# VectorE sums the scale columns of three modulation chunks, x leads the one load queue, small vectors go to ScalarE's queue

## The chip, the cores and the metric

The kernel runs on all 8 cores of one Trainium2 chip as one program without communication between the cores. Each core computes half of the tokens of one of four batch entries; both cores of a batch entry compute the keys and values of all its 256 tokens. The metric is the device time of the slowest core in microseconds. Before the change it was 228.03 us, the median of 3 runs (227.53, 228.03 and 249.14).

## What is computed

Six modulation vectors come from one small product, and two blocks use them:

```python
mod = (silu(c) @ wmod).reshape(4, 6, 1, 512)          # sa, ca, ga, sb, cb, gb
h = layernorm(x) * (1 + ca) + sa                      # x: (4, 256, 512)
q, k = rms_norm(h @ Wq + bq, gq), rms_norm(h @ Wk + bk, gk)   # 32 heads of 128
v = h @ Wv + bv
x = x + clip(ga) * (softmax(q k' / sqrt(128)) v @ Wo + bo)
h = layernorm(x) * (1 + cb) + sb
x = x + clip(gb) * (h @ W.T + bias + sum of 8 weighted LoRA products)
```

The change touches only the start: `sa` (shift) and `ca` (scale), the layernorm of x, and the loads around them. Everything is float32; key and value products are made of three products of a high and a low part.

## The kernel before

Each core holds x as two tiles of 128 tokens by 512 (`x_sb`). The 512 features are four slices of 128 (KT = 4). The program is written by hand, one instruction list for each engine, and semaphores alone order them.

**Start.** TensorE first runs 20 warm-up matmuls on constants (L762). ScalarE and VectorE make silu(c), one column for each slice of c. `mod1_columns(i)` (L742) makes the shift and the scale of feature slice i. It has as stationary operand one 128 x 128 block of `mod_w1` (slice k of the sum, shift or scale columns) and as moving operand the column of silu(c), repeated 128 times. Four such matmuls add up the shift, four the scale, so a chunk is 8 matmuls; the trace shows each float32 matmul as two records. `modulation1(i)` on VectorE (L474) copies one column of each result to `mod1` and adds 1 to the scale. Meanwhile VectorE makes mean and variance of x (L460, L463), one over the root with a Newton step, and the normalised `xn` (L471). TensorE transposes `xn` (L769) after the chunks 0 and 1, and makes chunks 2 and 3 after that. `affine(k)` on ScalarE (L318) applies shift and scale to transposed slice k, giving `h`.

**Queries and keys.** The heads are worked in 16 pairs. I call the matmuls of pair p "qp" and "kp". The order on TensorE is q0, k0, q1, k1, q2, k2 and so on. q0 and k0 use `h` and the weights as they are (L752, L783). From k1 on, keys are three products of high and low parts (L757): ScalarE rounds the weights to the high part (`hi_head` L313 for the two heads of pair 1, `hi_w` L309 for a whole pair), VectorE takes the difference as low part (`lo_head` L492, `lo_w` L487), and TensorE waits for it (`w_lo_done`). ScalarE squares each query (`square_q`, L329) and key (`square_k`, L336) for the root mean square. Its list there is: the four `affine`, then a wait for `small_in`, `square_q(0)`, `hi_head(2)`, `square_k(0)`, `hi_head(3)`, `square_q(1)`, `hi_w(2)`. VectorE's list after the four `modulation1` and `split_h` is: a wait for `small_in`, the gain product, `gain_q(0)` (L518), `bias_k(0)` (L508), `lo_head(2)`, `lo_head(3)`, and so on. `small_in` reaches 32 when both `vec` (the five head vectors) and `lora_col` (one number for each of 128 partitions) have landed.

**Loads.** SyncE issues all loads but x, in one queue: c, the four modulation chunks of 512 KB, q0's weights (512 KB), k0's by head (2 x 256 KB), `vec`, q1's, k1's by head, `lora_col`, q2's, k2's. There are six slots for weight pairs; from the seventh load on (q3's) each waits until a slot is free. ScalarE issues the two halves of x (L298), 256 KB each, as the first of its own queue.

**Rest.** 16 pairs later the value products start, interleaved with scores, softmax, transposes and the output projection over 32 heads; then the second layernorm, the feed-forward product and the store. In this part each step waits for an earlier step of the same kernel and not for the clock time at which it began.

Of the kernel before, what the change touches and what calls it, by code (L numbers as in the profile page):

```python
# [14 lines left out]
P = 128  # L15
KT = D // P
HALVES = NCORES // B
OWN = S // HALVES
TT = S // P
# [45 lines left out]
def after(eng, sem, n):  # L65
    if n > 0:
        eng.wait_ge(sem, n)


def adaln_block(nc, x, c_col, wmod_early, wmod_late, wk, wq, wv, wo, vecs, rows, w_ffn, lora_a_t, lora_b_t, lora_w, out):  # L70
    ctx = ExitStack()
    with ctx:
# [3 lines left out]
        def sem(name):  # L76
            return ctx.enter_context(nc.semaphore(name))
# [12 lines left out]
        x_sb = sb("x_sb", [P, TT, D])  # L90
        early = sb("early", [P, 4 * D])
        work = sb("work", [P, 8 * S])
# [38 lines left out]
        acc_k, acc_q = early[:, 2 * D:3 * D], early[:, 3 * D:4 * D]  # L131
        mod_acc = early[:, :].rearrange("p (m d) -> p m d", m=4)
        squared_k = [work[:, i * 2 * S:(i + 1) * 2 * S] for i in range(2)]
        squared_q = [work[:, (2 + i) * 2 * S:(3 + i) * 2 * S] for i in range(2)]
# [33 lines left out]
        var_ready, root_ready, xn_ready = sem("var_ready"), sem("root_ready"), sem("xn_ready")  # L168
        mod1_mm, mod1_ready, xT_mm, h_ready, h_hi, h_lo = (
            sem("mod1_mm"), sem("mod1_ready"), sem("xT_mm"), sem("h_ready"), sem("h_hi"), sem("h_lo"))  # L170
        w_hi_done, w_lo_done = sem("w_hi_done"), sem("w_lo_done")
# [36 lines left out]
        def _(sp):  # L208
            def load_mod1(i):
                sp.dma_start(mod_w1[:, i], wmod_early[i]).then_inc(mod1_in[i], 16)  # L210
# [33 lines left out]

            sp.dma_start(c_sb[:, :], c_col).then_inc(c_in, 16)
            load_mod1(0)
            load_mod1(1)
# [3 lines left out]
            load_stream(1)  # L251
            sp.dma_start(vec[:, :, :], vecs).then_inc(small_in, 16)
            load_stream(2)
            load_stream(3)
            sp.dma_start(lora_col[:, 0:1], lora_w).then_inc(small_in, 16)
            for i in range(4, STREAM):
# [39 lines left out]
        def _(act):  # L296
            for t in range(TT):
                act.dma_start(x_sb[:, t, :], x[t * P:(t + 1) * P, :]).then_inc(x_in[t], 16)  # L298
            act.wait_ge(const_ready, 1)
# [136 lines left out]
        def _(dve):  # L436
# [37 lines left out]
            def modulation1(i):  # L474
                dve.wait_ge(mod1_mm, i + 1)
                nc.vector.tensor_copy(mod1[:, 0, i:i + 1], mod_bank[i % 2][:, 0:1]).then_inc(mod1_ready, 1)
                nc.vector.tensor_scalar(mod1[:, 1, i:i + 1], mod_bank[i % 2][:, P:P + 1], 1.0, None, ALU.add).then_inc(mod1_ready, 1)
# [12 lines left out]
            def lo_head(n):  # L490
                dve.wait_ge(w_hi_done, n - 1)
                nc.vector.tensor_tensor(lo_pair[:, 1, n % 2], raw_pair[:, SLOT["k", 1], n % 2], hi_pair[:, 1, n % 2].bitcast(F32),  # L492
                                        ALU.subtract).then_inc(w_lo_done, 1)

            for i in range(KT):
                modulation1(i)
            for k in range(KT):
# [241 lines left out]
        def _(pe):  # L739
            mm = nc.tensor.matmul  # L740

            def mod1_columns(i):  # L742
                pe.wait_ge(mod1_in[i], 16)
                after(pe, mod1_ready, 2 * (i - 2) + 2)
                for m in range(2):
                    for k in range(KT):
                        last = mm(mod_bank[i % 2][:, m * P:(m + 1) * P], mod_w1[:, i, k, m * P:(m + 1) * P],
                                  silu[:, 2, k:k + 1].to_broadcast([P, P]), start=k == 0, stop=k == KT - 1)
                last.then_inc(mod1_mm, 1)

# [13 lines left out]
            mod1_columns(0)  # L764
            mod1_columns(1)
            pe.wait_ge(xn_ready, TT)
            for k in range(KT):
                for t in range(TT):
                    last = nc.tensor.transpose(xT_bank[k // 2][:, (k % 2) * S + t * P:(k % 2) * S + (t + 1) * P],  # L769
                                               xn[:, t, k * P:(k + 1) * P], ident[:])  # L770
            last.then_inc(xT_mm, 1)
            mod1_columns(2)
            mod1_columns(3)
# [245 lines left out]
```

## Time and profile before

| | |
|---|---|
| median of 3 runs | 228.03 us |
| profiled execution | 227.54 us |
| its span on the slowest core | 225.8 us (core 0) |
| spans of all cores | 223.4 to 225.8 us |
| TensorE busy | 216.2 us, 96% of the span, 1366 records |
| VectorE busy | 146.4 us, 65% |
| ScalarE busy | 110.8 us, 49% |
| chain that ended last | TensorE 83%, loads 6% (all of it `lora_col`), VectorE 3%, SyncE's queue 3% |
| bytes | 42.55 MB read by each core |

The span runs from the first to the last instruction of one core. The time of an execution is a little longer than the longest span. The chain is followed back from the last instruction, at each step to what released it; a piece of it in which a load stands means that the instruction behind it could only start once that load had landed. "Busy" of TensorE counts modelled ends, so two neighbouring groups overlap by some tenths of a microsecond.

### The profile page before, as it was taken

The numbers are of one execution on the slowest core, as the hardware profiler recorded it, in microseconds if no ns is written. First come the engines' busy times: TensorE is split into PE (matmuls) and PEld (weight loads), VectorE is DVE, ScalarE is ACT, GpSimd is POOL, SyncE is SP. The second block draws the span as 40 slices with busy tenths as digits, with TensorE's granted clock in tenths as the row PEclk, the third lists the DMA queues.
The fourth block names the chain that finished last, engine by engine and source line by source line (L and its number), as shares of the span: only waits on it lengthen the run. The fifth ranks groups of instructions, "written<-read, shape, count | busy, mean of one in ns | idle before, by whom it ended". The sixth has DMA issues, their size and how long they took to land.

```text
span 225.8 us, 3998 instructions; the slowest of 8 cores (223.4 to 225.8 us)
## 1 busy us (share of the span) xinstructions
PE 216.2 (96%) x1366; PEld 185.5 (82%) x1366; DVE 146.4 (65%) x384; ACT 110.8 (49%) x253; POOL 0.9 (0%) x8
## 2 busy tenths in 40 slices
PE   7999899999999999995999999999999999989985
PEld 7999899999999999984877776776777777766865
DVE  1325866787695879744476757865868877665561
ACT  5022545545453355443485655755557665435520
POOL 1000000000000000000000000000000000000000
PEclk9999999999999999979999999999999999999999
DMA  5989878998996991194114599977755913314101
GB/s 94 329 293 293 303 237 265 321 265 253 332 282 200 283 339 34 25 288 154 46 44 148 154 204 356 291 211 238 226 185 142 303 68 96 91 49 101 41 0 46
DMA packets 17011, 43.07 MB, mean 191 GB/s; under 512 B 2144, under 2 KB 2656, under 8 KB 16352
## 3 DMA queue, kind: packets, MB, share of 16 engines
q1 hardware_dynamic: 16704, 42.30, 62.5%
q10 hardware_dynamic: 288, 0.52, 0.9%
q8 instruction: 11, 0.18, 0.4%
q14 instruction: 8, 0.07, 0.1%
HBM read 42.55 MB, written 0.26 MB: 190 GB/s over the span
## 4 chain that ended last, share of the span: by engine, by line
PE 83%; DMA 6%; DVE 3%; SPq 3%; ACT 1%; issue 1%; ACTq 0%; DVEq 0%
PE bank L821 20%; PE bank L757 19%; PE bank L752 11%; PE bank L857 10%; DMA lora_col<-lora_w 6%; PE bank L828 6%; PE bank L849 6%; PE bank L839 3%; PE bank L948 2%; PE bank L892 1%; SPq L226 1%; PE bank L864 1%; SPq L210 1%; PE bank L873 1%; PE bank L881 1%
## 5 line engine op out<-in xcount | busy, mean ns | idle before, releaser
L821 PE MATMUL bank<-w_hi,hcat 128*128 128x512 f32 x128 | 46.4, 444 | 2.5 <-DVE v L599 2.5
L757 PE MATMUL bank<-hcat,w_hi 128*128 128x256 f32 x240 | 44.8, 287 | 0.9 <-DVE w_lo L492 0.9
L757 PEld LDWEIGHTS bank<-hcat,w_hi 128*128 128x128 f32 x240 | 37.2, 191 | 1.1 <-issue 1.1
L757 PE MATMUL bank<-hcat,w_lo 128*128 128x256 f32 x120 | 33.9, 283 | 0.0
L752 PE MATMUL bank<-h,w_raw 128*128 128x128 f32 x256 | 31.2, 275 | 0.0
L821 PEld LDWEIGHTS bank<-w_hi,hcat 128*128 128x128 f32 x128 | 24.4, 194 | 7.6 <-issue 2.9
L752 PEld LDWEIGHTS bank<-h,w_raw 128*128 128x128 f32 x256 | 30.1, 192 | 0.1
L857 PE MATMUL bank<-wo_raw,oT 128*128 128x512 f32 x58 | 29.7, 594 | 0.0
L585 DVE CUSTOM_DVE_ANT_0 work<-bank,rk 128x256 f32<-128x256 f32 x32 | 13.6, 424 | 21.0 <-PE bank L828 18.3
L821 PE MATMUL bank<-w_lo,hcat 128*128 128x512 f32 x64 | 25.7, 402 | 0.0
L391 ACT ACTIVATE work<-bank 128x256 f32<-128x256 f32 x32 | 12.3, 383 | 27.2 <-PE bank L839 27.2
L385 ACT ACTIVATE work<-work,negmax,rms 128x256 f32<-128x256 f32 x32 | 19.2, 600 | 8.9 <-DVE negmax L588 8.7
L757 PEld LDWEIGHTS bank<-hcat,w_lo 128*128 128x128 f32 x120 | 22.9, 191 | 0.0
L839 PEld LDWEIGHTS bank<-ident,work 128*128 128x128 f32 x64 | 8.7, 142 | 16.8 <-issue 11.5
L309 ACT ACTIVATE w_hi<-w_raw 128x1024 fp32r<-128x1024 f32 x14 | 14.8, 1058 | 15.1 <-issue 15.1
L534 DVE TENSOR_TENSOR w_lo<-wv_raw,w_hi 128x512 fp32r<-128x512 f32 x32 | 21.8, 685 | 0.4 <-ACT w_hi L345 0.4
L849 PEld LDWEIGHTS bank<-work,v 128*128 128x128 f32 x128 | 19.0, 190 | 2.9 <-issue 0.6
L487 DVE TENSOR_TENSOR w_lo<-w_raw,w_hi 128x1024 fp32r<-128x1024 f32 x14 | 17.1, 1223 | 4.7 <-ACT w_hi L309 4.7
L849 PE MATMUL bank<-work,v 128*128 128x128 f32 x128 | 19.5, 275 | 0.2 <-ACT oT L397 0.2
L345 ACT ACTIVATE w_hi<-wv_raw 128x512 fp32r<-128x512 f32 x32 | 19.5, 623 | 0.0
L828 PE MATMUL bank<-kT,qT 128*128 128x256 f32 x64 | 18.9, 380 | 0.0
L336 ACT ACTIVATE work<-kT 128x512 f32<-128x512 f32 x15 | 9.4, 626 | 16.0 <-DVE kT L510 16.0
(132 smaller groups left out, 274.6 us busy)
## 6 DMA issues: line engine op xcount, KB each, us to landing
w_raw<-wq SPq DMA_DIRECT2D x16, 512.0 KB, 6.0
wv_raw<-wv SPq DMA_DIRECT2D x32, 256.0 KB, 6.6
wo_raw<-wo SPq DMA_DIRECT2D x32, 256.0 KB, 4.0
w_raw<-wk SPq DMA_DIRECT2D x14, 512.0 KB, 6.6
w_raw<-wmod_late SPq DMA_DIRECT2D x4, 1024.0 KB, 7.8
wv_raw<-wmod_early SPq DMA_DIRECT2D x4, 512.0 KB, 8.8
w_raw<-wk SPq DMA_DIRECT2D x4, 256.0 KB, 13.3
w_raw<-w_ffn SPq DMA_DIRECT2D x1, 1024.0 KB, 10.0
```

Of the source, the lines that this page charges most:

```text
L309: nc.scalar.activation(hi_pair[:, p % SPLIT], raw_pair[:, SLOT["k", p]], ACT.Copy).then_inc(w_hi_done, 2)
L345: nc.scalar.activation(hi_chunk[:, c % WV_SLOTS], raw_chunk[:, c % WV_SLOTS], ACT.Copy).then_inc(wv_hi, 1)
L385: nc.scalar.activation(prob[n % PROBS], scaled[n % 2], ACT.Exp, scale=rms[:, 4, 0:1], bias=negmax[:, n % 2:n % 2 + 1], accum_out=rowsum[:, ...
L487: nc.vector.tensor_tensor(lo_pair[:, p % SPLIT], raw_pair[:, SLOT["k", p]], hi_pair[:, p % SPLIT].bitcast(F32), ALU.subtract).then_inc(w_l ...
L534: nc.vector.tensor_tensor(lo_chunk[:, s], raw_chunk[:, s], hi_chunk[:, s].bitcast(F32), ALU.subtract).then_inc(wv_lo, 1)
L752: return mm(q_place(n), raw_pair[:, SLOT["q", n // 2], n % 2, k, :], h[:, k, 0:OWN], start=k == 0, stop=k == KT - 1)
L757: last = mm(k_place(n), lhs[:, s, n % 2, k, :], hcat[:, k, rhs], start=k == 0 and i == 0, stop=k == KT - 1 and i == 2)
L821: last = mm(v_bank[t][:, :], hcat[:, k, lhs], rhs[:, s], start=k == 0 and i == 0, stop=k == KT - 1 and i == 2)
L828: mm(s_bank[n % 2][:, 0:S], qT[:, n], kT[:, n], start=True, stop=True).then_inc(s_mm, 1)
L839: last = nc.tensor.transpose(t_bank[n % 2][:, k * P:(k + 1) * P], prob[n % PROBS][:, k * P:(k + 1) * P], ident[:])
L849: last = mm(o_place(n), v[:, n // HPG, k, n % HPG * HD:(n % HPG + 1) * HD], pT[n % 2][:, k, :], start=k == 0, stop=k == TT - 1)
L857: mm(sum_bank[:, :], oT[:, n % 2], wo_raw[:, n % WO_RAW], start=n == 0, stop=n == GATED_WO - 1).then_inc(wo_mm, 1)
```

## The change

x is now issued first behind c on SyncE's queue, and `vec` and `lora_col` are issued by ScalarE in x's place. TensorE transposes `xn` directly after chunk 0. For chunks 1 to 3 the shift half stays as it was. For the scale half VectorE (`weigh_scale`) multiplies each of the four weight blocks with its column of silu(c) and adds them up into one 128 x 128 tile, in one of two buffers in `work`; TensorE then needs a single matmul with that tile and a tile of ones. VectorE does the sum for chunk i + 1 ahead of `modulation1(i)`. Chunk 0 is unchanged.

```diff
+        scale_acc = [work[:, i * P:(i + 1) * P] for i in range(2)]
...
             sp.dma_start(c_sb[:, :], c_col).then_inc(c_in, 16)
+            for t in range(TT):
+                sp.dma_start(x_sb[:, t, :], x[t * P:(t + 1) * P, :]).then_inc(x_in[t], 16)
             load_mod1(0)
...
             load_stream(1)
-            sp.dma_start(vec[:, :, :], vecs).then_inc(small_in, 16)
             load_stream(2)
             load_stream(3)
-            sp.dma_start(lora_col[:, 0:1], lora_w).then_inc(small_in, 16)
...
         def _(act):
-            for t in range(TT):
-                act.dma_start(x_sb[:, t, :], x[t * P:(t + 1) * P, :]).then_inc(x_in[t], 16)
+            act.dma_start(vec[:, :, :], vecs).then_inc(small_in, 16)
+            act.dma_start(lora_col[:, 0:1], lora_w).then_inc(small_in, 16)
...
+            def weigh_scale(i, k):
+
+                acc, tile = scale_acc[i % 2], mod_w1[:, i, k, P:2 * P]
+                if k == 0:
+                    dve.wait_ge(mod1_in[i], 16)
+                    after(dve, mod1_mm, i - 1 if i > 2 else 0)
+                    ins = nc.vector.tensor_scalar(acc, tile, silu[:, 2, 0:1], None, ALU.mult)
+                else:
+                    dve.wait_ge(mod1_weighed, KT * (i - 1) + k)
+                    ins = nc.vector.scalar_tensor_tensor(out=acc, in0=tile, scalar=silu[:, 2, k:k + 1], in1=acc, op0=ALU.mult, op1=ALU.add)
+                ins.then_inc(mod1_weighed, 1)
+
             for i in range(KT):
+                if i + 1 < KT:
+                    for k in range(KT):
+                        weigh_scale(i + 1, k)
                 modulation1(i)
...
-                for m in range(2):
+                for m in range(2 if i == 0 else 1):
                     for k in range(KT):
                         last = mm(mod_bank[i % 2][:, m * P:(m + 1) * P], mod_w1[:, i, k, m * P:(m + 1) * P],
                                   silu[:, 2, k:k + 1].to_broadcast([P, P]), start=k == 0, stop=k == KT - 1)
+                if i:
+                    pe.wait_ge(mod1_weighed, KT * i)
+                    last = mm(mod_bank[i % 2][:, P:2 * P], scale_acc[i % 2], ones[:], start=True, stop=True)
                 last.then_inc(mod1_mm, 1)
...
             mod1_columns(0)
-            mod1_columns(1)
             pe.wait_ge(xn_ready, TT)
...
             last.then_inc(xT_mm, 1)
+            mod1_columns(1)
             mod1_columns(2)
```

## Rows read from the trace of the kernel before

**Rows 1.** spans and mean granted TensorE clock of the cores.
```profile
core 0: 225.8 us, clock 0.992
core 1: 225.2 us, clock 0.992
...
core 6: 223.4 us, clock 1.000
```

**Rows 2.** chain of waits in order of time, core 0: start us, us, what.
```profile
7.89 14.01 DMA lora_col<-lora_w
...
98.02 4.44 PE bank L821 x12
```

**Rows 3.** instructions in order of time, core 0, TensorE: start us, us, instruction.
```profile
8.56 3.81 PE L747 MATMUL bank<-silu,wv_raw 128*128 128x128 f32 x32
...
12.21 1.09 PE L769 MATMUL bank<-ident,early 128*128 128x128 f32 x8
...
13.14 3.74 PE L747 MATMUL bank<-silu,wv_raw 128*128 128x128 f32 x32
...
16.72 1.95 PE L752 MATMUL bank<-h,w_raw 128*128 128x128 f32 x16
...
24.84 0.47 PE L757 MATMUL bank<-hcat,w_hi 128*128 128x256 f32 x2 [0.94 <-DVE w_lo L492]
...
29.50 0.48 PE L757 MATMUL bank<-hcat,w_hi 128*128 128x256 f32 x2
```

**Rows 4.** the same view, core 0, VectorE and ScalarE.
```profile
8.64 0.69 DVE L460 BATCH_NORM_STATS2 stats<-x_sb 128x6 f32<-128x512 f32 x1 [4.05 <-DMA x_sb<-x]
...
15.45 0.56 ACT L318 ACTIVATE h<-bank,mod 128x256 f32<-128x256 f32 x1 [1.09 <-DVE mod L477]
...
21.93 0.62 ACT L329 ACTIVATE early<-bank,vec 128x128 f32<-128x128 f32 x2 [4.12 <-DMA lora_col<-lora_w]
...
22.44 0.63 ACT L313 ACTIVATE w_hi<-w_raw 128x512 fp32r<-128x512 f32 x1
...
23.23 0.87 DVE L508 TENSOR_SCALAR kT<-bank,vec 128x256 f32<-128x256 f32 x2
...
24.01 0.68 DVE L492 TENSOR_TENSOR w_lo<-w_raw,w_hi 128x512 fp32r<-128x512 f32 x1
...
25.73 1.06 ACT L309 ACTIVATE w_hi<-w_raw 128x1024 fp32r<-128x1024 f32 x1
...
26.89 1.23 DVE L487 TENSOR_TENSOR w_lo<-w_raw,w_hi 128x1024 fp32r<-128x1024 f32 x1 [0.24 <-ACT w_hi L309]
```

**Rows 5.** loads, core 0: issues of the four chunks, then time to landing.
```profile
L210 SPq DMA_DIRECT2D wv_raw<-wmod_early x4: 423/428/443, 1.2 to 2.6; - x4
...
wv_raw<-wmod_early SPq DMA_DIRECT2D x1, 512.0 KB, 11.3
w_raw<-wq SPq DMA_DIRECT2D x1, 512.0 KB, 12.2
...
9.80 0.97 SPq L228 DMA_DIRECT2D w_raw<-wk  x1
...
w_raw<-wk SPq DMA_DIRECT2D x1, 512.0 KB, 15.8
```

**Rows 6.** instructions in order of time, core 1, around k2.
```profile
26.03 1.06 ACT L309 ACTIVATE w_hi<-w_raw 128x1024 fp32r<-128x1024 f32 x1 [1.42 <-DMA w_raw<-wk]
...
28.48 0.50 PE L757 MATMUL bank<-hcat,w_hi 128*128 128x256 f32 x2
```

**Rows 7.** groups by line and shape, VectorE: count, busy us, mean ns.
```profile
L607 DVE SCALAR_TENSOR_TENSOR early<-w_raw,silu,early 128x512 f32<-128x512 f32 x12 | 9.0, 746 | 0.0
...
L574 DVE TENSOR_SCALAR diag<-ident,rms 128x128 f32<-128x128 f32 x2 | 0.5, 282 | 0.0
```

**Rows 8.** stretches of 2 us, core 0; last columns: clock, DMA share, GB/s.
```profile
18.00:20.00 2.00, 2.00 (x13) 1.84 (x13) 1.69 (x6) 0.00 (x0) 0.00 (x0) 1.00 0.80 204
20.00:22.00 2.00, 2.00 (x11) 1.75 (x10) 0.08 (x1) 0.07 (x1) 0.00 (x0) 1.00 1.27 360
```

More of the change, by code:

```diff
@@ L168, in adaln_block @@
         var_ready, root_ready, xn_ready = sem("var_ready"), sem("root_ready"), sem("xn_ready")
-        mod1_mm, mod1_ready, xT_mm, h_ready, h_hi, h_lo = (
-            sem("mod1_mm"), sem("mod1_ready"), sem("xT_mm"), sem("h_ready"), sem("h_hi"), sem("h_lo"))
+        mod1_weighed, mod1_mm, mod1_ready, xT_mm, h_ready, h_hi, h_lo = (
+            sem("mod1_weighed"), sem("mod1_mm"), sem("mod1_ready"), sem("xT_mm"), sem("h_ready"), sem("h_hi"), sem("h_lo"))
         w_hi_done, w_lo_done = sem("w_hi_done"), sem("w_lo_done")
```

## The prediction

> **What bounds the kernel now.** I read the cores first, then the chain of waits, then TensorE's order of time from 0 to 30 us, then the landings of the loads that it runs into. The slowest cores differ by half a microsecond [rows 1], so more than one must gain. The chain is TensorE for 83% of its length (the table above), and the one large foreign piece is the load of `lora_col`: issued at 7.89, landed at 21.90 [rows 2]. From the second key pair on, all that follows is paced by TensorE or by hand-overs relative to it, so the change is worth what it moves the start of the third key pair, k2, which stands at 29.50 [rows 3]. From that point to the end core 0 takes 196.3 us, and core 1, where k2 starts at 28.48 [rows 6], takes 196.7. In both cases that includes a clock dip (below).
>
> Ahead of k2, TensorE has no hole but one: 0.94 us before k1, for w_lo [rows 3]. Behind that hole stands a row of waits: ScalarE's square of q0 and the split of k1 (L313) only start after `lora_col`, at 21.93 and 22.44, and VectorE's w_lo follows at 24.01 [rows 4]. The loads are close behind TensorE: modulation chunk 3 was issued at 2.6 and took 11.3, so it landed at 13.9; q0's weights were issued right behind it (about 3.0) and took 12.2, so 15.3; k2's were issued at 9.80 and took 15.8, so 25.6 [rows 5]. ScalarE began to split k2 at 25.73 [rows 4], which leaves no slack there.
>
> **The change, part by part** (core 0's clock, the profiled execution of 227.54 us with its span of 225.8, so 1.74 lie around the span; the median of the three runs is 228.03, 0.5 above).
>
> *TensorE's records.* A modulation chunk is 8 matmuls, 16 records; two chunks take 13.14 to 16.72, 0.112 each [rows 3]. Chunks 1 to 3 drop the 8 records of the scale half and gain 2: 3 x 6 x 0.112 = 2.0 us less. Chunk 0 ends halfway between 8.56 and 12.21, at 10.4, and the transposes, 0.93, come next, if `xn` is there.
>
> *x on the one queue.* The second half of x reached VectorE at 8.64 [rows 4], `xn` was done by 12.2. It must come 1.8 earlier to be ready at 10.4. Bounds: as now (8.6), or right behind the first half (about 4). Ahead of 2 MB of modulation weights I take about 6, so no wait. With the upper bound the transposes start at 12.2 and q0 at 12.21 + 0.93 + 3 x 1.12 = 16.5. SyncE issues two x loads ahead of the modulation loads (0.43 each by [rows 5]) and two small ones fewer; the modulation loads queue behind x's bytes anyway, and k2's issue is 16 us ahead of its landing, so issue time costs nothing. SyncE's next load, q3's (it waits for q0's matmuls to free the slot), is issued 1.2 earlier, behind k2's in the same queue, and TensorE wants it only 2.9 us after k2 starts. ScalarE's queue gives up two issues for two, ahead of its Exp for SiLU; the warm-up matmuls cover it up to 8.56. Half a microsecond more would still lie 4 us ahead of that.
>
> *VectorE's sums.* Per chunk a 128x128 tensor_scalar, 0.282, and three scalar_tensor_tensor. The trace has that only at 512 columns, 0.746 [rows 7]; the ends are therefore 0.28 and 0.75 each. I take 0.30, near the row of the same width, and allow 0.1 for the hand-overs of the chain: 1.3 us a chunk; ends 1.2 and 2.6. Chunk 1 is summed from its landing near 10.0 to 11.3, before TensorE wants it at 12.2. Behind each sum on VectorE stand the two copies of the chunk before, and behind them ScalarE's affine and TensorE's bank: chunk 0's copy slips to 11.4, harmless. Chunk 3 lands at 13.9: sums until 15.2, TensorE's closing matmul until 15.45, copies until 15.9, affine (0.56 [rows 4]) until 16.5, while q0 needs that slice 12 records after its start. q0's weights are there at 15.3. So q0 starts at 15.5, 1.2 earlier than 16.72. The DMA takes back 0.9 of the 2.0.
>
> *The small vectors early.* The wait for `small_in` goes. What is late next: k1's own weights. They stand ahead of `lora_col` in the queue, so they land by 21.9; head 0 has 256 KB and a small load behind it, 0.7 us at 360 GB/s, so about 21.1. ScalarE splits head 2 until 21.7; VectorE, after the key bias (0.87) that follows k0, has w_lo (0.69) at 22.4 [rows 4]. TensorE had 7.18 from q0 to the end of q1 (16.72 to 24.84 less 0.94 [rows 3]), so it arrives at k1 at 15.5 + 7.2 = 22.7. The hole closes; k1 is 2.1 earlier.
>
> *k2.* TensorE's route: 22.7 + 4.66 (24.84 to 29.50) = 27.4. The weights' route: 25.6, then 1.06 on ScalarE and 1.23 on VectorE with their hand-overs, as now from 25.73 to 28.12 [rows 4], and the matmul at 28.2. On core 1 these are already the same today: ScalarE idle 1.42 for the load, the split at 26.03, k2 at 28.48 [rows 6]. So core 1 gains only what the load gains, and the slowest core is set by whichever straggler is last. What speeds the load up: `lora_col` is 128 rows of 4 bytes. Around its slot, 18 to 20, the queue moved 204 GB/s, against 360 in the next stretch [rows 8]: up to 2 x 156/360 = 0.9 us, and 80 KB of `vec` at 360 is 0.2 more, both moved to a time when the DMA starts up. Between 0 and 1.1 I take 0.7, nearer the upper end, as the slump stands just there.
>
> *Sum.* Core 0: max(27.4, 28.2 - 0.7) = 27.5, 2.0 less, span 223.8. Core 1: 28.48 - 0.7 = 27.8, span 224.5. Plus 1.74: 226.2.
>
> A rule bears on this last term. The Trainium skill's HBM Reference (Specifications) says that the two cores of a pair share one stack's bandwidth, some 358 GB/s each. By that rule bytes set the landing, and the change leaves them alone. That is the second rival.
>
> **The rivals.**
> 1. *TensorE's route on every core.* The loads gain over 1 us and k2 starts at 27.4 or a little under: 27.2 + 196.7 + 1.74 = 225.6, and 224.9 where q0's weights come earlier too. For: on core 0 the two routes lie only 0.8 apart, and the slump is large enough. Against: cores 0 and 1 both began the split near 26, so one late load among eight cores is the rule.
> 2. *The load lands as now.* Core 1 keeps 28.48. A straggler of 25.9 on any core gives 225.2 + 1.74 = 226.9. For: bytes are the same. Against: the slump of [rows 8].
> 3. *Slower.* x had its own queue beside the modulation's. If two queues moved more at once than one does, everything from chunk 0 on lands later: 0.5 MB at 300 GB/s, between the two stretches of [rows 8], is 1.7 us. On core 1 this passes straight to k2: 225.2 + 1.7 + 1.74 = 228.6. It decides once k2's weights land over 0.6 later than 25.9 (what lies between 226.9 and 227.54), and then at VectorE's split (L487), not at TensorE's modulation. Against: stretches with one queue reached 360 [rows 8]. The Trainium skill's DMA: Bandwidth & Descriptors (Issuing engines are not separate DMA queues) says that both queues run on the same 16 engines, which speaks against it as well.
> 4. *The clock.* At 98.02 twelve records took 4.44 [rows 2], in a dip that core 6 didn't have (clock 1.000, span 223.4 [rows 1]); it costs about 1.6. The new front has short holes before chunk 3. A dip there would give back up to 1.6: 227.8. If instead the late dip missed every core: 224.6. Both need all or the worst of eight cores to change.
> 5. *The change does nothing* because `small_in` wasn't last: excluded on core 0 by the hole.
>
> **How the numbers follow.** Forecast 226.2, chance 0.45 (225.8 to 226.6). Rival 1: 0.25. Rival 2: 0.15. Rival 3: 0.10. Rival 4: 0.05. The range 224.9 to 227.7 leaves out most of rival 3 and half of rival 4 and, with the costlier VectorE bound (chunk 3's sums until 16.5, q0 at 16.8, k2 at 16.8 + 7.2 + 4.7 = 28.7), holds the rest; rival 1's fastest end is its low end. The whole effect is 0.8%, and about 2% is what a measurement of this kernel can tell from no change. Faster by 2% would need 223.0, past every case but two that come together: 0.03. Slower by 2%, 232, has no mechanism here beyond the front's loads all slipping: 0.03. Within: 0.94.
>
> **What would show it.** L747 with 40 records in place of 64; the transposes near 10.4; q0 near 15.5; no ScalarE idle on `lora_col` before L329; no hole before k1; k2's first matmul near 27.5 to 27.8 on the slowest core, with ScalarE's L309 idle on the DMA. Wrong, if k2 starts later than 28.5 (rival 3), or if chunk 3's closing matmul waits past 16.7 (VectorE's sums mis-sized), or if the 196.5 us behind k2 don't stay.

## The result, and the profile after

The changed kernel took 228.32 us, the median of 22 runs (226.7 to 255.91), against 229.56 of the kernel before, also 22 runs: ratio 0.9951 (0.9929 to 0.9974). The direction was forecast, and so, nearly, was the step: 1.34 us below the profiled execution, 0.6%, against 0.5% measured. The level was not: 226.2 was forecast, and 228.32 lies above the range's end of 227.7. Two things are behind that, and neither stands in my sum as it should. The front (up to k2) was mis-sized in three terms that partly cancel. And the slowest core is mostly picked by clock dips (stretches in which TensorE is granted half its clock) late in the kernel, of which the execution that my sum was made against had few. The ratios leave out a few disturbed runs (hence 255.91), and four experiments, e8 to e11, have none, since every core of their chip ran at a lowered granted clock; of them only what lies before q0 is read.

The spans of the cores after the change (to be read beside [rows 1]):

```profile
core 0: 224.7 us, clock 0.992
core 1: 224.5 us, clock 0.992
core 2: 225.6 us, clock 0.992
core 3: 224.4 us, clock 0.991
core 4: 224.0 us, clock 0.992
core 5: 225.6 us, clock 0.992
core 6: 226.7 us, clock 0.984
core 7: 223.9 us, clock 0.992
```

Core 6 is the slowest, 226.7, at the lowest clock. In order of time, its instructions in the front and one late in the kernel (start us, us, instruction; in brackets the wait before it and what ended it), then the issue of the four chunks and the time to landing of chunk 0's load, then stretches of the same core (from:to, length, busy us of TensorE, weight loads, VectorE, ScalarE, GpSimd; the granted clock is the third column from the end):

```profile
9.17 2.02 PE L763 MATMUL bank<-silu,wv_raw 128*128 128x128 f32 x16 [1.36 <-DMA wv_raw<-wmod_early]
...
22.52 0.63 ACT L314 ACTIVATE w_hi<-w_raw 128x512 fp32r<-128x512 f32 x1 [3.96 <-DMA w_raw<-wk]
...
24.02 0.48 PE L776 MATMUL bank<-hcat,w_hi 128*128 128x256 f32 x2 [0.94 <-DVE w_lo L493]
...
28.68 0.48 PE L776 MATMUL bank<-hcat,w_hi 128*128 128x256 f32 x2
...
106.02 0.70 PE L840 MATMUL bank<-w_hi,hcat 128*128 128x512 f32 x2 [2.54 <-DVE v L615]
...
2.10 2.66 SPq L211 DMA_DIRECT2D wv_raw<-wmod_early  x4
...
wv_raw<-wmod_early SPq DMA_DIRECT2D x1, 512.0 KB, 6.9
...
93.00:97.00 4.00, 4.00 (x31) 3.77 (x29) 1.33 (x3) 0.14 (x2) 0.00 (x0) 0.97 0.70 209
97.00:100.40 3.40, 3.40 (x11) 2.78 (x11) 2.04 (x11) 2.68 (x5) 0.00 (x0) 0.53 0.95 202
103.90:107.30 3.40, 1.28 (x5) 1.15 (x6) 1.54 (x5) 1.37 (x5) 0.00 (x0) 0.96 0.09 35
107.30:110.70 3.40, 3.40 (x10) 2.60 (x10) 1.19 (x4) 0.00 (x0) 0.00 (x0) 0.54 0.00 0
```

The transposes and the sums take the matmuls away that they should, and k2 starts at 28.68. But chunk 0's load was issued at 2.10 and landed 6.9 later, at 9.0; TensorE waited 1.36 for it and started at 9.17, where [rows 3] has 8.56 without a wait. The wait for `lora_col` is gone [rows 4]. ScalarE now waits 3.96 for k1's weights themselves, until 22.52, where the prediction had them land at about 21.1, and the hole before k1, 0.94, is as long as that of [rows 3]. From k2 to the end this core takes 198.0 us, not 196.5, since it meets two dips. The clock fell near 97, during the one-column matmuls of the sums of squares (97.00 to 100.40 at 0.53, though TensorE's busy time fills the 4.00 us before it). It fell again near 107, just behind TensorE's wait of 2.54 for the copy of v (from 103.90 to 107.30 it was busy for 1.28 of 3.40).

The second reading is core 0, the front alone (TensorE in order of time, then two stretches):

```profile
10.31 2.67 PE L763 MATMUL bank<-silu,wv_raw 128*128 128x128 f32 x16 [2.48 <-DMA wv_raw<-wmod_early]
...
12.78 1.91 PE L787 MATMUL bank<-ident,early 128*128 128x128 f32 x8
...
14.48 1.26 PE L763 MATMUL bank<-silu,wv_raw 128*128 128x128 f32 x8
...
18.04 1.95 PE L771 MATMUL bank<-h,w_raw 128*128 128x128 f32 x16
...
29.75 0.48 PE L776 MATMUL bank<-hcat,w_hi 128*128 128x256 f32 x2
...
8.00:11.50 3.50, 1.19 (x10) 1.22 (x11) 1.89 (x8) 0.00 (x0) 0.00 (x0) 1.00 0.98 287
11.70:15.10 3.40, 3.40 (x19) 3.40 (x18) 2.55 (x10) 0.37 (x1) 0.00 (x0) 0.53 0.99 373
```

Here chunk 0 landed at 10.2. TensorE stood idle 2.48, then the clock fell: the end of chunk 0 and the transposes ran at half clock (12.78 to 14.48 for eight transposes that take 0.93 in [rows 3]). q0 started at 18.04, 1.3 later than before, and k2 at 29.75. This was the fourth rival's place, on one core of eight. It then had no late dip and ended at 224.7, in the middle of the field. The Trainium skill's TensorE: Matmul & The Clock Gate (HAM oscillation) describes waits for loads that put a matmul kernel back to the low clock. The trace agrees on core 0, with 0.53 in the stretch that follows the hole; cores 3 and 6 waited 1.87 and 1.36 at the same place and kept their clock there.

Averaged over the eight cores of each profiled execution (my means of the same instructions in each core's order of time; "lands" is the start of the issue plus the time to landing; q0, k1 and k2 are starts):

| us | chunk 0 lands | chunk 0 starts | chunk 3 lands | q0 starts | k1 starts | k2 starts | k2's weights land |
|---|---|---|---|---|---|---|---|
| before | 7.9 | 8.5 | 13.0 | 16.6 | 24.2 | 28.9 | 24.4 |
| changed | 9.1 | 9.2 | 14.1 | 16.3 | 23.5 | 28.2 | 24.6 |

So TensorE gained 1.0 between chunk 0 and q0 (7.1 after 8.1), 0.4 between q0 and k1, and lost 0.7 at the start. k2 moved 0.66 us in this pair of executions.

### The profile page after: what moved, and what is told of

Read it like the earlier page. It is cut to its first block, busy times and chain, and to the rows that moved or that the text cites. A ratio compares the mean times of both kernels' runs of the same rounds, so it can differ in the third digit from the quotient of the medians.

```text
span 226.7 us, 3975 instructions; the slowest of 8 cores (223.9 to 226.7 us)
## 1 busy us (share of the span) xinstructions
PE 215.6 (95%) x1348; PEld 183.9 (81%) x1348; DVE 149.8 (66%) x396; ACT 110.4 (49%) x253; POOL 0.9 (0%) x8
## 4 chain that ended last, share of the span: by engine, by line
PE 82%; DMA 8%; DVE 3%; SPq 3%; issue 1%; ACT 1%; DVEq 0%; ACTq 0%
PE bank L840 21%; PE bank L776 19%; PE bank L771 11%; PE bank L876 10%; DMA w_raw<-wk 7%; PE bank L847 6%; PE bank L868 6%; PE bank L858 3%; PE bank L967 2%; PE bank L911 1%; DMA wo_raw<-wo 1%; SPq L211 1%; PE bank L892 1%; PE bank L900 1%; SPq L227 1%
## 5 line engine op out<-in xcount | busy, mean ns | idle before, releaser
L840 PE MATMUL bank<-w_hi,hcat 128*128 128x512 f32 x128 | 47.2, 451 | 2.5 <-DVE v L615 2.5
L840 PEld LDWEIGHTS bank<-w_hi,hcat 128*128 128x128 f32 x128 | 25.1, 200 | 7.8 <-issue 2.9
L876 PE MATMUL bank<-wo_raw,oT 128*128 128x512 f32 x58 | 29.7, 594 | 0.0
L601 DVE CUSTOM_DVE_ANT_0 work<-bank,rk 128x256 f32<-128x256 f32 x32 | 13.5, 423 | 21.5 <-PE bank L847 19.0
L392 ACT ACTIVATE work<-bank 128x256 f32<-128x256 f32 x32 | 12.3, 383 | 28.6 <-PE bank L858 28.5
L840 PE MATMUL bank<-w_lo,hcat 128*128 128x512 f32 x64 | 26.2, 409 | 0.0
L310 ACT ACTIVATE w_hi<-w_raw 128x1024 fp32r<-128x1024 f32 x14 | 14.8, 1058 | 17.7 <-issue 16.7
L776 PEld LDWEIGHTS bank<-hcat,w_lo 128*128 128x128 f32 x120 | 22.9, 191 | 0.0
L847 PE MATMUL bank<-kT,qT 128*128 128x256 f32 x64 | 19.4, 388 | 0.0
L337 ACT ACTIVATE work<-kT 128x512 f32<-128x512 f32 x15 | 9.4, 627 | 15.6 <-DVE kT L526 15.6
## 6 DMA issues: line engine op xcount, KB each, us to landing
w_raw<-wk SPq DMA_DIRECT2D x4, 256.0 KB, 13.3
```

The lines of the kernel that those rows point to most:

```text
L310: nc.scalar.activation(hi_pair[:, p % SPLIT], raw_pair[:, SLOT["k", p]], ACT.Copy).then_inc(w_hi_done, 2)
L776: last = mm(k_place(n), lhs[:, s, n % 2, k, :], hcat[:, k, rhs], start=k == 0 and i == 0, stop=k == KT - 1 and i == 2)
L840: last = mm(v_bank[t][:, :], hcat[:, k, lhs], rhs[:, s], start=k == 0 and i == 0, stop=k == KT - 1 and i == 2)
L847: mm(s_bank[n % 2][:, 0:S], qT[:, n], kT[:, n], start=True, stop=True).then_inc(s_mm, 1)
L876: mm(sum_bank[:, :], oT[:, n % 2], wo_raw[:, n % WO_RAW], start=n == 0, stop=n == GATED_WO - 1).then_inc(wo_mm, 1)
```

## The experiments

**The parts, one by one** (one chip, base 230.43 us). e1 has the sums and the new place of the transposes with the loads as before. e2 only moves `vec` and `lora_col`, behind x on ScalarE's queue. e3 only moves x. e4 is the changed kernel with x back on ScalarE's queue.

```diff
# e4, against the changed kernel
-            for t in range(TT):
-                sp.dma_start(x_sb[:, t, :], x[t * P:(t + 1) * P, :]).then_inc(x_in[t], 16)
             load_mod1(0)
...
+            for t in range(TT):
+                act.dma_start(x_sb[:, t, :], x[t * P:(t + 1) * P, :]).then_inc(x_in[t], 16)
             act.dma_start(vec[:, :, :], vecs).then_inc(small_in, 16)
# e1, as e4, and vec and lora_col back too
             load_stream(1)
+            sp.dma_start(vec[:, :, :], vecs).then_inc(small_in, 16)
             load_stream(2)
             load_stream(3)
+            sp.dma_start(lora_col[:, 0:1], lora_w).then_inc(small_in, 16)
...
-            act.dma_start(vec[:, :, :], vecs).then_inc(small_in, 16)
-            act.dma_start(lora_col[:, 0:1], lora_w).then_inc(small_in, 16)
# e2, against the kernel before
             load_stream(1)
-            sp.dma_start(vec[:, :, :], vecs).then_inc(small_in, 16)
             load_stream(2)
             load_stream(3)
-            sp.dma_start(lora_col[:, 0:1], lora_w).then_inc(small_in, 16)
...
         def _(act):
             for t in range(TT):
                 act.dma_start(x_sb[:, t, :], x[t * P:(t + 1) * P, :]).then_inc(x_in[t], 16)
+            act.dma_start(vec[:, :, :], vecs).then_inc(small_in, 16)
+            act.dma_start(lora_col[:, 0:1], lora_w).then_inc(small_in, 16)
# e3, against the kernel before
             sp.dma_start(c_sb[:, :], c_col).then_inc(c_in, 16)
+            for t in range(TT):
+                sp.dma_start(x_sb[:, t, :], x[t * P:(t + 1) * P, :]).then_inc(x_in[t], 16)
             load_mod1(0)
...
-            for t in range(TT):
-                act.dma_start(x_sb[:, t, :], x[t * P:(t + 1) * P, :]).then_inc(x_in[t], 16)
```

e1: 

> Only VectorE's sums and the transposes next to chunk 0; all loads as before. Theory (x ahead of chunk 0 on one queue costs the front what the sums win): chunk 0's matmuls start at the end of the warm-up on every core (8.1 to 8.9), but xn is only ready near 10.2 to 12.2, so the transposes wait up to 1.8; k1 still waits for lora_col as before (k1 near 24 to 24.8), so k2 gains nothing: ratio 1.000 +- 0.002. Rival (the sums are the real gain and the loads give nothing): k2 1 us earlier, ratio 0.996.

Measured: 1.0007 (0.9971 to 1.0043). e2: 

> Only vec and lora_col on ScalarE's queue, behind x; compute and order as before. Theory: the hole before k1 closes (0.2 to 1.0 on five of eight cores), TensorE runs without a hole from 8.5 to k2 at 28.3 to 28.6, mean k2 0.4 to 0.5 earlier than before, ratio 0.997 to 0.998. Rival (the whole measured gain, 0.995, comes from this part): k2 0.7 or more earlier, ratio 0.995. Rival 2 (k2's weights set k2): ratio 1.000.

Measured: 1.0002 (0.9965 to 1.0039). e3: 

> Only x ahead of chunk 0 on SyncE's queue; vec and lora_col stay there, compute and order as before. Theory: chunk 0 lands 0.5 to 2 us later, TensorE waits for it on most cores (start 8.2 to 10.3), so q0, k1 and k2 are later by 0.3 to 1.0 and now and then a clock dip follows the hole in the front; ratio 1.002 to 1.006. Rival (one queue moves as much as two and k1, k2 hang on later loads only): ratio 1.000.

Measured: 1.0072 (1.0034 to 1.0110). e4: 

> The changed kernel with x back on ScalarE's queue, ahead of vec and lora_col. Theory: chunk 0 starts at 8.1 to 8.9 on every core, no dip in the front; transposes wait for xn until 10.2 to 12.2, q0 near 14.5 to 16.5; k2 at 27.0 to 28.2, mean 27.6, against 28.2 in the changed kernel; ratio to the kernel before 0.992 to 0.994. Rival (k2's weights bound k2 whatever leads the queue): k2 as in the changed kernel, ratio 0.995.

Measured: 0.9983 (0.9947 to 1.0019).

| us, mean of 8 cores | chunk 0 lands | chunk 0 starts | chunk 3 lands | q0 | k1 | k2 | k2's weights land |
|---|---|---|---|---|---|---|---|
| e1, sums (loads as before) | 8.2 | 8.6 | 13.4 | 16.7 | 24.6 | 29.4 | 25.6 |
| e2, small vectors | 8.4 | 8.7 | 14.7 | 17.3 | 24.4 | 29.1 | 25.7 |
| e3, x first | 8.9 | 9.0 | 14.2 | 17.3 | 25.0 | 29.7 | 25.5 |
| e4, sums and small vectors | 8.3 | 8.8 | 14.2 | 17.2 | 24.3 | 28.9 | 24.9 |

One row each, e1 on its core 3 and e3 on its core 0 (TensorE in order of time):

```profile
12.00 1.09 PE L787 MATMUL bank<-ident,early 128*128 128x128 f32 x8 [1.64 <-DVE early L472]
```
```profile
9.58 3.81 PE L747 MATMUL bank<-silu,wv_raw 128*128 128x128 f32 x32 [1.67 <-DMA wv_raw<-wmod_early]
```

In e1 the sums win nothing because the transposes stand before chunk 1 and wait 1.64 for `xn`. In e3, the only part that is slower on its own, chunk 0 is waited for. With the small vectors alone early, chunk 3 lands at 14.7, against 13.4 in e1, which has the loads of before, and k2's weights come no earlier (25.7 against 25.6). That the small loads hold up the weights behind them is the nearest reading; e10 below doesn't fit it. My term for k2's weights, 0.7 earlier, is contradicted. In e2 no core has a hole before k1 any more, but q0 starts 0.6 later than in e1. e4's transposes wait for `xn` again; with the vectors early it is 0.3 ahead of e1 at k1 and 0.5 at k2, but k2, at 28.9, is far from the 27.6 that I expected. Neither the sums (e1) nor the small vectors (e2) give the 0.5% alone; e4's interval reaches down to 0.9947, so by its time it can't be told from the whole. That the early x is what lets the sums save TensorE's time is argued from e1's wait for `xn`; f12 below gets as far without it.

**Chunk 0 ahead of x** (second chip, base 229.15; the kernel before is profiled there too, as b0).

```diff
# e5, against the changed kernel
+            load_mod1(0)
             for t in range(TT):
                 sp.dma_start(x_sb[:, t, :], x[t * P:(t + 1) * P, :]).then_inc(x_in[t], 16)
-            load_mod1(0)
```

b0: 

> The kernel before, profiled on this chip, as the base of the others' front. Theory: k1 held by lora_col on most cores, k2's first matmul near 29.0 to 29.5 on the mean of the cores, spans 223 to 224 without a clock dip after 90 us, 225 to 226 with one, 227 with two. Rival (the front sets the slowest core): spans follow k2 and not the dips.

Measured: k2 at 28.7 on the mean, spans 223.4 (clock 1.000), and 224.1 to 226.5 on the seven cores with a dip. e5: 

> The changed kernel with modulation chunk 0 ahead of x on SyncE's queue, x ahead of chunks 1 to 3. Theory (whatever is second of these two is what TensorE waits for): chunk 0 lands by 7, its matmuls start at the end of the warm-up, 7.8 to 8.9; x lands near 8.5 to 9 instead of 6 to 7, xn near 12, so the transposes wait 1.3 to 1.8 and q0 stands near 16.5, k2 within 0.3 of the changed kernel on the mean; ratio 0.995 to 0.998. Rival (chunk 0's late landing alone costs the change its gain): k2 0.7 earlier than in the changed kernel, ratio 0.991 to 0.993.

Measured: 1.0116 (1.0076 to 1.0156), the worst of all, and worse than either theory. Chunk 0 landed at 6.5, which helps nobody, x at 8.9; on core 1:

```profile
12.79 1.97 PE L787 MATMUL bank<-ident,early 128*128 128x128 f32 x8 [2.80 <-DVE early L472]
...
18.45 1.95 PE L771 MATMUL bank<-h,w_raw 128*128 128x128 f32 x16
...
12.50:15.90 3.40, 3.11 (x16) 3.11 (x17) 2.87 (x11) 0.57 (x1) 0.00 (x0) 0.53 1.01 301
```

TensorE stands idle 2.80 for `xn`, the clock falls, and q0 starts at 18.45. Seven of eight cores waited 1.96 to 2.80 there; five of the eight fell to half clock between 12 and 14. I had priced the wait and not the dip behind it.

**The late dips.** Their two places are the twelve one-column matmuls (24 records) for the sums of squares and the 2.5 us in which TensorE waits for a copy of v.

```diff
# e6, against the changed kernel
-                    last = mm(rms_bank[:, i:i + 1], block, ones[:, 0:1], start=j == 0, stop=j == len(blocks) - 1)
+                    last = mm(rms_bank[:, i * P:(i + 1) * P], block, ones[:], start=j == 0, stop=j == len(blocks) - 1)
...
-            nc.vector.tensor_scalar(rms[:, 0], rms_bank[:, 0:TT + 1], 1.0 / INNER, RMS_EPS, ALU.mult, ALU.add).then_inc(rms_var, 1)
+            nc.vector.tensor_scalar(rms[:, 0], rms_bank[:, 0:(TT + 1) * P].rearrange("p (i n) -> p i n", n=P)[:, :, 0], 1.0 / INNER, RMS_EPS, ALU.mult, ALU.add).then_inc(rms_var, 1)
# e7, as e6, and
             values(3)
+            for i in range(10):
+                mm(bank[4][:, 0:P], ones[:], ident[:], start=True, stop=True)
             values(4)
```

e6: 

> The changed kernel; the 12 matmuls of the sums of squares near 95 us take 128 columns of ones in place of 1 (same results, TensorE's time there bounded by the weight loads, so at most 0.3 longer). Theory (the slowest core is the one with most clock dips, and the dip at 97 to 99 follows on the stretch of one-column matmuls): no core dips at 96 to 102, those at 105 to 108 stay; ratio to the kernel before 0.989 to 0.992. Rival (the dip follows on something else before it): dips as before, ratio 0.995 to 0.997.

Measured: 0.9944 (0.9915 to 0.9972). e7: 

> As the last one, and 10 idle matmuls on constants between values(3) and values(4), where TensorE sits idle 2.5 us for the copy of v. Theory: 20 records of 0.11 are 2.2 us, inside the hole; no dip at 105 to 108 either, every core spans 222 to 223.5, ratio 0.981 to 0.986. Rival (the dips are not what separates the cores): ratio as the changed kernel's, 0.995, or above it if the filling pushes values(4) back.

Measured: 0.9864 (0.9843 to 0.9886). Stretches of core 3 in both, first e6, then e7:

```profile
97.00:100.40 3.40, 3.40 (x22) 2.97 (x21) 1.61 (x10) 2.01 (x4) 0.00 (x0) 1.00 0.96 272
102.60:106.00 3.40, 0.85 (x4) 0.65 (x4) 1.97 (x8) 1.76 (x5) 0.00 (x0) 0.96 0.61 231
106.00:109.40 3.40, 3.40 (x10) 2.67 (x9) 0.73 (x4) 0.00 (x0) 0.00 (x0) 0.54 0.00 0
```
```profile
97.00:100.40 3.40, 3.40 (x18) 2.86 (x17) 2.34 (x12) 2.42 (x5) 0.00 (x0) 1.00 0.93 295
102.60:106.00 3.40, 3.08 (x15) 2.43 (x14) 1.54 (x7) 0.00 (x0) 0.00 (x0) 1.00 0.02 9
106.00:109.40 3.40, 3.40 (x22) 2.95 (x21) 1.94 (x7) 2.52 (x7) 0.00 (x0) 1.00 0.33 77
```

In e6 no core falls at 96 to 102 any more, and the place at 105 to 108 stays: four of eight cores have it (one fell at 59.2 besides, cause unknown). In e7 no core falls between 90 and 110, and the one below clock 1.000 is a core with a dip in the front at 11.5, behind a wait of 2.24 for chunk 0. e6 alone missed its expected 0.989 to 0.992: while one place is left, some core of eight still meets it.

**The change with the late dips out** (third chip, base 229.28). f7 is e7 again, f9 is the kernel before with e7's two edits, f11 is f7 with `vec` and `lora_col` back in their old places, f12 takes a part of the change: sums for chunks 2 and 3 alone, the transposes, x and `vec` where they were, and `lora_col` behind a later stream load, with its own semaphore, for which VectorE waits only where it first needs the scaled column.

```diff
# f11, against f7
             load_stream(1)
+            sp.dma_start(vec[:, :, :], vecs).then_inc(small_in, 16)
             load_stream(2)
             load_stream(3)
+            sp.dma_start(lora_col[:, 0:1], lora_w).then_inc(small_in, 16)
...
-            act.dma_start(vec[:, :, :], vecs).then_inc(small_in, 16)
-            act.dma_start(lora_col[:, 0:1], lora_w).then_inc(small_in, 16)
# f12, beside e7's edits, against the kernel before
-            sp.dma_start(lora_col[:, 0:1], lora_w).then_inc(small_in, 16)
             for i in range(4, STREAM):
                 load_stream(i)
+                if i == 6:
+                    sp.dma_start(lora_col[:, 0:1], lora_w).then_inc(lora_w_in, 16)
...
+            modulation1(0)
+            modulation1(1)
+            for i in (2, 3):
+                for k in range(KT):
+                    weigh_scale(i, k)
+            modulation1(2)
+            modulation1(3)
...
-                for m in range(2):
+                for m in range(2 if i < 2 else 1):
```

f7: 

> The changed kernel with the wide sums and the filled hole, again. Theory: ratio to the kernel before 0.985 to 0.988, k2 near 28.2 on the mean of the cores, no dip between 90 and 110.

Measured: 0.9879 (0.9850 to 0.9908). f9: 

> The kernel before with the same two edits. Theory (the change's own effect is what it moves k2, 0.55 to 0.65 us): ratio 0.989 to 0.991, k2 near 28.8. Rival (the change's 0.995 came from fewer dips in its runs): same as f7, 0.985 to 0.988. Rival 2 (more than k2 is gained): 0.993 or above.

Measured: 0.9925 (0.9894 to 0.9955). f11: 

> f7 with vec and lora_col back in SyncE's queue. Theory: chunk 3 and q0's weights land 0.6 earlier than in f7 (13.6 and 14.9), q0 starts 0.5 earlier, then a hole of 1.0 to 1.7 ahead of k1 for lora_col, k1 at 24.0 to 24.6, k2 at 28.8 to 29.2: ratio 0.989 to 0.991. Rival (the early small loads take back all that they give): ratio as f7's.

Measured: 0.9965 (0.9940 to 0.9991). f12: 

> Both clock edits; x on ScalarE's queue as before, vec in its old place, lora_col behind q3's weights on its own semaphore, chunks 0 and 1 whole on TensorE with the transposes behind them as before, VectorE's sums for chunks 2 and 3 alone. Theory (x on its own queue brings the stream 0.5 to 1 us earlier; two sums fit where TensorE would otherwise run matmuls; no wait for lora_col): chunk 0 starts at 8.3 without a wait, transposes at 12 without a wait, q0 near 15.2, k1 near 22.5 without a hole, k2 at 27.0 to 27.6: ratio 0.981 to 0.984. Rival (the stream, not TensorE's records, sets q0): q0 at 16, k2 as in f7, ratio as f7's.

Measured: 0.9878 (0.9851 to 0.9904).

| us, mean of 8 cores | chunk 0 lands | chunk 0 starts | chunk 3 lands | q0 | k1 | k2 | k2's weights land |
|---|---|---|---|---|---|---|---|
| f9, before | 8.0 | 8.4 | 13.3 | 16.4 | 24.1 | 28.8 | 24.1 |
| f7, changed | 9.1 | 9.3 | 14.2 | 16.3 | 23.7 | 28.3 | 24.9 |
| f11, small vectors back | 8.7 | 8.9 | 13.5 | 15.5 | 24.5 | 29.3 | 24.8 |
| f12 | 8.1 | 8.4 | 13.3 | 15.8 | 22.9 | 27.7 | 24.6 |

The medians of the dies' spans, first f7, then f9:

```profile
die 0 (median of its cores): 223.5 us, clock 1.000
die 1 (median of its cores): 223.7 us, clock 1.000
```
```profile
die 0 (median of its cores): 223.7 us, clock 1.000
die 1 (median of its cores): 224.3 us, clock 1.000
```

All sixteen cores have clock 0.999 or 1.000. The rest between f7 and f9, 0.9879 against 0.9925, is what the change is worth, about 0.5%, the same as with the dips in. The two intervals nearly touch; the spans of the cores say it more sharply. In the six executions of f7 that its ratio counts the mean span of the eight cores is 222.8 to 223.5 us (223.2 over all), in the four of f9 224.0 to 224.4 (224.2 over all). So at equal clock the change is worth 1.0 us, and the rival that it won by meeting fewer dips is out. The profiled pair alone shows less: there the mean spans differ by 0.5 us, as do the starts of k2 (28.8 and 28.3). f11 shows what the small vectors are for (core 4, ScalarE's square, then k1):

```profile
22.01 0.62 ACT L330 ACTIVATE early<-bank,vec 128x128 f32<-128x128 f32 x2 [5.26 <-DMA lora_col<-lora_w]
...
24.93 0.47 PE L776 MATMUL bank<-hcat,w_hi 128*128 128x256 f32 x2 [2.07 <-DVE w_lo L493]
```

Without them x and the sums bring q0 to 15.5 for nothing: ScalarE waits for `lora_col` until 22.01, and k1 has a hole of 2.07. With them early, chunk 3 lands 0.8 later and q0 starts 0.8 later, but k2 starts 1.0 earlier: the removed wait is the larger of the two. f11's 0.9965 is also poorer than the 0.989 to 0.991 that I expected, and than f9's 0.9925, the kernel with no part of the change. Its mean spans are 224.5 to 225.2. A part of that is the clock: in 7 of its 12 executions some core shows a dip, and in the profiled one core 1 fell at 24.0, in a hole of 2.61 before k1. f12 has both (core 0, TensorE):

```profile
7.83 3.81 PE L766 MATMUL bank<-silu,wv_raw 128*128 128x128 f32 x32
...
11.48 1.09 PE L791 MATMUL bank<-ident,early 128*128 128x128 f32 x8
...
15.20 1.95 PE L774 MATMUL bank<-h,w_raw 128*128 128x128 f32 x16
...
22.27 0.47 PE L779 MATMUL bank<-hcat,w_hi 128*128 128x256 f32 x2
...
26.91 0.48 PE L779 MATMUL bank<-hcat,w_hi 128*128 128x256 f32 x2
```

No wait from the warm-up to k2, which starts at 26.91 here and at 27.7 on the mean, 0.6 ahead of f7. Its time is nevertheless f7's, where 0.981 to 0.984 was expected: in f12 one core's weights for k2 came late (split at 26.45, k2 at 28.89), as the second rival has it, and that core had one of the two longest spans. The slowest of eight doesn't get the mean's gain; I can't say more than that f12 is no worse. The fastest versions measured are f12 and f7 (the kernel of e7), 1.2 to 1.4% under the kernel before.

**Landings only** (fourth chip). e9 and e11 are f9 and f11; e8 is e7 with `WARM` 24 in place of 20; e10 is e7 with `vec` in its old place and `lora_col` later still.

```diff
# e8, against e7
-WARM, WARM_TAIL = 20, 5
+WARM, WARM_TAIL = 24, 5
# e10, against e7
             load_stream(1)
+            sp.dma_start(vec[:, :, :], vecs).then_inc(small_in, 16)
...
                 load_stream(i)
+                if i == 6:
+                    sp.dma_start(lora_col[:, 0:1], lora_w).then_inc(lora_w_in, 16)
...
-            act.dma_start(vec[:, :, :], vecs).then_inc(small_in, 16)
-            act.dma_start(lora_col[:, 0:1], lora_w).then_inc(small_in, 16)
```

e8: 

> e7 with 24 warm-up matmuls in place of 20, so that TensorE is busy until 8.8 to 9.8 where chunk 0 lands at 8.7 to 10.2. Theory (of the front only the hole ahead of chunk 0 and the dip after it cost the slowest core; q0 waits for chunk 3 and its own weights anyway): no dip near 12, mean k2 within 0.3 of e7's 28.19, its largest value under 29.2; ratio 0.984 to 0.987. Rival (TensorE's start sets k2): k2 0.5 to 0.9 later on the mean, ratio 0.989.

e9: 

> The kernel before with e7's two edits for the clock and nothing of the change. Theory (the change moves k2 by 0.55 to 0.65 and nothing else, the dips are the rest of what separates the runs): no dips at 97 to 108, spans 222.5 to 224.5, ratio 0.989 to 0.991, that is 0.003 to 0.004 above e7's 0.986. Rival (the change's gain is partly fewer dips): ratio 0.993 or more. Rival 2 (the change brings nothing once the dips are out): 0.986.

e10: 

> e7 with vec back in its old place of SyncE's queue (ahead of q1's weights) and lora_col loaded behind q3's weights, on its own semaphore that nothing in the front waits for. Theory (small loads put early delay the stream to chunk 3 by 1 us, and lora_col is not needed in the front): chunk 3 lands near 13.3 in place of 14.0, q0 near 15.7, k1's weights near 20.4, k2 at 27.5 to 27.9 on the mean; ratio 0.981 to 0.984. Rival (what delays the stream is x on the one queue, and the small loads cost nothing there): landings as in e7, ratio 0.985 to 0.987.

e11: 

> e7 with vec and lora_col back in their old places on SyncE's queue: the change without its small vectors. Theory: chunk 3 and q0's weights land up to 1 earlier and q0 starts up to 0.5 earlier, but k1 waits for lora_col again (landed near 21.5 to 22), k1 at 24.3 to 24.8 with a hole of 1 to 1.5, k2 near 29.0; ratio 0.989 to 0.991. Rival (the early small loads cost as much as the wait that they remove): k2 as in e7, ratio 0.986.

Measured, chunk 0 / chunk 3 / q0's weights land: e8 8.9 / 14.2 / 15.5, e9 7.9 / 13.1 / 14.8, e10 8.7 / 14.2 / 15.6, e11 8.5 / 13.4 / 14.9. With x on the one queue chunk 0 lands 0.6 to 0.7 us later on three chips (e11 against e9, f11 against f9, e3 against e1), with the small vectors early another 0.4. e10 spoke against its theory: without small loads in the first microseconds chunk 3 still landed at 14.2. It issues the same loads in the same order as e11 until k1's weights are out, and yet lands chunk 3 0.8 later. So one execution of each doesn't settle what holds up the middle of the stream. In e8 one of eight cores waited for chunk 0, 0.34, and none fell to half clock in the front; what the longer warm-up does to the time is open.

## Why the prediction was right or wrong

- *What bounds the kernel* held in the main: in f7, f9 and f12, with the dips out, every core takes 194.6 to 195.8 us from k2 to its end. But "196.5 behind k2", which includes one dip, was a number of one lucky execution. In the 18 runs of the changed kernel that the ratio counts, eight cores each, the 33 core spans at clock 1.000 average 222.6, the 89 at 0.991 or 0.992 average 224.7, and the 22 at 0.984 or 0.985 average 226.2; in 11 of the 18 runs the slowest core was one of the last kind. The profiled execution of before had none of those, and its 227.54 stands at the very bottom of that kernel's 22 runs (227.53 to 262.63). **This is the step that failed for the level**: 1.74 + span of a good execution was taken as the median of many. The sum even leaves out the 0.5 by which it had said that this execution lay below the median of three. In its own terms, 27.8 + 196.7 + 1.74 was to be the slowest core; the profiled execution has 28.68 + 198.0 + 1.8 = 228.5. Of the 2.3 above the forecast 0.9 stands in k2 and 1.3 behind it, where this core met a second dip; no rival had that (the fourth has a dip in the front, or none at all). The kernel before is at 229.56 with more runs, and 229.56 less the 1.34 of my sum is 228.2, against 228.32 measured; that the step came out so near is in part luck, as its terms didn't.
- *The signs of being wrong* that the prediction names came true in part: k2 later than 28.5 on three cores (28.68, 29.35 and 29.75), and 198.0 us behind k2 on the slowest. On core 2 chunk 3's closing matmul started at 17.32, past 16.7, since the chunk landed at 15.8 there and not because the sums were long.
- *TensorE's records* were right: chunk 0 to q0 shrank from 8.1 to 7.1 (forecast 8.2 to 6.9).
- *VectorE's sums* took 0.35 for each scalar_tensor_tensor, not 0.30, and 1.45 a chunk, not 1.3; little hung on it. Groups of the changed kernel:

```profile
L505 DVE SCALAR_TENSOR_TENSOR work<-wv_raw,silu,work 128x128 f32<-128x128 f32 x9 | 3.2, 352 | 0.3
...
L502 DVE TENSOR_SCALAR work<-wv_raw,silu 128x128 f32<-128x128 f32 x3 | 0.8, 280 | 0.0
```

- *x on the one queue*, the term of the sum that failed: "the modulation loads queue behind x's bytes anyway, so issue time costs nothing". Chunk 0 landed at 9.1 in place of 7.9, TensorE started 0.7 later on the mean, and the cover that I named (the warm-up up to 8.56) was used up. q0 was due at 15.5 and came at 16.3. It is the third rival's place, at two thirds of its price and without its outcome: between q0 and k1 the removed wait won back 0.4 on the mean, and k2's weights were not what most cores waited for. SyncE now spends 0.90 on x's two issues before it issues chunk 0's at 2.10, [rows 5] have 1.2. The Trainium skill's DMA: Bandwidth & Descriptors (Issuing engines are not separate DMA queues) grants a second queue just that, the issue time. The gap of 0.7 between the landings of chunk 0 in f9 and f11 is near that size; no run separates it from other causes.
- *The small vectors*: the hole before k1 shrank, as forecast: its mean goes from 0.47 to 0.12, with k1's own weights next, as named. On the slowest core it stayed at 0.94, since these weights came 1.4 later than forecast. And the move was priced as free, while chunk 3 lands 0.8 later with it (f7 against f11, one execution each).
- *k2's weights 0.7 earlier* was wrong: 24.6 after 24.4. Only core 4 waited for them there (5.02 from k1 to k2); the other seven had TensorE's route to k2 and were not hurt. k2 was due at 27.5 to 27.8 and came at 28.2 on the mean, 29.75 at worst.
- The second rival, that bytes set the landing, describes k2's weights better than my term did. Its time, 226.9, fell with the level.
- The fourth rival, a dip in the front, happened behind a late chunk 0 on one core of eight in three executions (core 0 here, core 7 in e7, core 5 in e11); with chance 0.05 and as a mishap of the slowest core it was under-weighed. The late dip missing every core, its other half, is what e7 makes happen on purpose.

## What to carry to other kernels

When the metric is the slowest of eight cores, take the base from many runs and ask first what separates the cores; here the spans step by 1.5 to 2.1 us with each clock dip (222.6, 224.7, 226.2), against the 1.0 us that the change is worth at equal clock. Ahead of the first large load the issue order is part of its landing time: here chunk 0 came 0.6 to 0.7 us later behind x's two issues of 0.90 together, though x's bytes were moved in parallel before. Fill a hole of TensorE's that can't be closed, and give matmuls that only sum a full moving width where the weight load sets their pace anyway: it cost a few lines here and no time that shows, and won 0.7% (f9), against the 0.5% of the change under study.

## What was not expected of the hardware

TensorE's clock fell although the profile shows it busy: 24 records of 128x1 matmuls in a row, with the engine at 100% by the busy share, stand before or across each fall at 96 to 101; with 128x128 in their place, at the same pace (0.107 to 0.114 us a record), it didn't fall there in any of the 48 core executions profiled with it (e6, e7, f7, f9, f11 and f12). At the other place each fall came around the end of a hole of 2.5 us, on some cores and not on others. And in the front core 0 lost 2.5 us of waiting plus 1.4 us by half clock (transposes 1.70 for 0.93, chunk 0 2.47 for 1.83) to one load that landed 1.8 us later than before (10.2 after 8.4).
